# Three changes in one kernel of four layers: attention maxima turned by VectorE and sent through DRAM, the softmax division on GpSimd, the recurrence's powers computed in an earlier stage

### What is the reference?

```python
# layer 0: softmax attention, 16 heads of 64 channels, 4 sequences of 1024
q, k, v = (split_heads(x @ w) for w in (w_q, w_k, w_v))
attn = jax.nn.softmax(jnp.einsum('bnqd,bnkd->bnqk', q, k) * HEAD_DIM ** -0.5, axis=-1)
o = jnp.einsum('bnqk,bnkd->bnqd', attn, v)          # then heads joined: o
y = o @ w_proj + b_proj + x                         # "the first projection", then a layer norm

# layer 2: a diagonal complex recurrence, written as a long convolution
A_t = jnp.power(A_c[None, :], t[:, None])           # the powers, 1024 per channel
kernel = (C_c[None, :] * A_t * B_c[None, :]).T
y = convolution(u, jnp.real(kernel)) + D * u        # by FFT in the reference
```

### What does the change do?

In the wide attention VectorE transposes the merged maxima in blocks of 32 x 32 (bf16), and SyncE stores them to DRAM and reads them back as the two rows of `shift`; TensorE's transposes and VectorE's spread are gone. The maxima are looked at one unit earlier (`LEAD`), and TensorE waits for `shift` only ahead of the last pair of score matmuls. The division is done by GpSimd in four parts between its additions. The projections are issued in two halves of 64 output columns, and their order changes. The powers of the recurrence are made by VectorE in the stage of the first projection, stored to DRAM (five arrays of 512 KB) and read by the recurrence stage. The loop of the first projection is unrolled.

```diff
-    LEAD = U - 11
+    LEAD = U - 12
-    BEFORE = {0: 0, 1: 1, 3: 3, 4: 4, 5: 5}
-    Q0_STEP, SUM_STEP, TURN1_STEP, TURN0_STEP = 1, 2, 2, 6
+    BEFORE, K1_STEP = {0: 0, 1: 2, 3: 3, 4: 4, 5: 5}, 0
+    SUM_STEP, INVERT_STEP = 2, 4
+    OUT_PARTS = {(1, 4): 0, (1, 5): 1, (1, 6): 2, (1, 7): 3}
+    MAX_AT = {(U - 1 + LEAD) % U: 1, PER_HALF - 1 + LEAD: 0}
...
+            def lower(i, slot, c):
+                sp.wait_ge(max_ready, NC * i + c + 1)
+                for j in range(BLOCKS):
+                    sp.dma_start(max_d[slot, c].rearrange("a (j q) -> a j q", j=BLOCKS)[:, j, :],
+                                 nmaxT[j * BLK:j * BLK + heads * TPC, c, :]).then_inc(shift_out, DMA)
+                sp.wait_ge(shift_out, DMA * BLOCKS * (NC * i + c + 1))
+                for h in range(heads):
+                    sp.dma_start(shift[h * HD:h * HD + 1, slot, c * CH:(c + 1) * CH],
+                                 max_d[slot, c].rearrange("(h a t) q -> h a (t q)", h=heads, a=1)[h]).then_inc(shift_in[slot], DMA)
...
             def body(i, slot, first, final):        # SyncE
                 if not final:
                     sp.wait_ge(made, len(PIECES) * (i + 1))
                     load_in(i + 2, slot, w_d)
+                lower(i, slot, 1)
                 if not first:
                     factors(i - 1, 1 - slot)
+                if not final:
+                    lower(i + 1, 1 - slot, 0)
+                if not first:
                     store(i - 1, 1 - slot)
...
                         nc.gpsimd.tensor_tensor(own, before, prob[:, u % NPROB, :, :], ALU.add).then_inc(added, 1)
+                        if (c, j) in OUT_PARTS and not first:
+                            normalise(i - 1, 1 - slot, OUT_PARTS[c, j])
+
+            def normalise(i, slot, part):           # GpSimd
+                if part == 0:
+                    pool.wait_ge(inv_back, DMA * heads * (i + 1))
+                    pool.wait_ge(read_out, NC * (i + 1))
+                width = NC * CH // len(OUT_PARTS)
+                c, q = divmod(part * width, CH)
+                own = out[:, slot, c, q:q + width]
+                nc.gpsimd.tensor_tensor(own, own, invB[:, c, q:q + width], ALU.mult).then_inc(normed, 1)
...
-            def turn(i, c):
-                pe.wait_ge(merged, NC * i + c + 1)
-                nc.tensor.transpose(small[:, 0:P], nmax[:], ident[:]).then_inc(turned, 1)
...
                     for k, (px, pw) in enumerate(PARTS):
-                        last = mm(small[:], w[pw][:, slot, WHICH[what], :], xb[px][:, slot, half * CH:(half + 1) * CH],
-                                  start=(k == 0), stop=(k == 2))
+                        for h in range(heads):
+                            last = mm(small[rows_of(h), :], w[pw][:, slot, WHICH[what], rows_of(h)], xb[px][:, slot, half * CH:(half + 1) * CH],
+                                      start=(k == 0), stop=(k == 2))
...
-            def spread(i, slot, c):
-                dve.wait_ge(turned, NC * i + c + 1)
...
+                dve.wait_ge(merged, NC * i + c + 1)
                 if any_before:
-                    dve.wait_ge(turned, NC * i + c)
+                    dve.wait_ge(shift_out, DMA * BLOCKS * (NC * (i - 1) + c + 1))
+                V.transpose(nmaxT[:, c, :], nmax[:, c, :]).then_inc(max_ready, 1)
...
-            def normalise(i, slot):                 # VectorE
-                dve.wait_ge(inv_back, DMA * heads * (i + 1))
-                dve.wait_ge(read_out, NC * (i + 1))
-                V.tensor_tensor(out[:, slot, :, :], out[:, slot, :, :], invB[:], ALU.mult).then_inc(normed, 1)
...
+def residual_projection(nc, name, o_d, w, bias, s, beside):     # in place of output_projection
...
+            sp.dma_start(wt[:], w.rearrange("(k p) d -> p k d", p=P)).then_inc(consts, DMA)
+            sp.dma_start(bias_b[:], broadcast_rows(bias)).then_inc(consts, DMA)
+            for i in range(NCH):
+                if i >= 2:
+                    sp.wait_ge(projected, i - 1)
+                sp.dma_start(o[:, i % 2, :, :], ...).then_inc(o_loaded[i % 2], DMA)
+                if i == 0:
+                    job.load(sp)                    # six columns of parameters
+            job.store(sp)                           # waits for the powers, stores 2.6 MB, waits for that
...
+            job.begin(dve, nc)
+            dve.wait_ge(consts, 2 * DMA)
+            for k in range(3):
+                job.double(k)
+            for i in range(NCH):
+                take(i)                             # adds bias and the sum to s
+                if i + 3 < job.LOG:
+                    job.double(i + 3)
+                elif i + 3 == job.LOG:
+                    job.weigh()                     # four operations of 128 x 1024, then the store may start
...
             for b in range(BATCH):                  # recurrence stage, VectorE: the powers are read
-                link(V.tensor_tensor(vr[:], Er[:], u[:, b, :], ALU.mult))
+                if b == 0:
+                    dve.wait_ge(kept_in[0], DMA)
+                link(V.tensor_tensor(vr[:], Er, u[:, b, :], ALU.mult))
...
```

More of the change, by code:

```diff
@@ L277, in _ @@
                 sp.wait_ge(in_loaded[n], INS * DMA)
+            sp.wait_ge(consts, 4)
+            lower(0, 0, 0)
             iterations(sp, body)
@@ L286, in _ @@
             nc.gpsimd.memset(ones[:], 1.0).then_inc(consts, 1)
-            nc.gpsimd.memset(sel[:], SHIFT).then_inc(consts, 1)
+            nc.gpsimd.memset(sel[:], 1.0).then_inc(consts, 1)
             nc.gpsimd.memset(nmax[:], 0.0).then_inc(consts, 1)
[L289 to L293, removed]
+            nc.gpsimd.memset(shift[:], 0.0).then_inc(consts, 1)
             def body(i, slot, first, final):
@@ L312, in body @@
                         nc.gpsimd.tensor_tensor(own, before, prob[:, u % NPROB, :, :], ALU.add).then_inc(added, 1)
+                        if (c, j) in OUT_PARTS and not first:
[8 more added lines that the diff above has]
+                nc.gpsimd.tensor_tensor(own, own, invB[:, c, q:q + width], ALU.mult).then_inc(normed, 1)
             iterations(pool, body)
+            for part in range(len(OUT_PARTS)):
+                normalise(NI - 1, 1, part)
         @block.tensor
@@ L329, in scores @@
                 for n, (ks, qs) in enumerate(((hi, hi), (hi, lo), (lo, hi), (None, None))):
+                    if ks is None and t == 0:
+                        pe.wait_ge(shift_in[slot], DMA * heads * (NC * (i // 2) + c + 1))
                     for h in range(heads):
@@ L364, in project @@
                         for k, (px, pw) in enumerate(PARTS):
-                            last = mm(small[:, t * P:(t + 1) * P], xb[px][:, slot, (half * TPC + t) * P:(half * TPC + t + 1) * P],
-                                      w[pw][:, slot, WHICH[what], :], start=(k == 0), stop=(k == 2))
+                            for h in range(heads):
+                                tokens = slice((half * TPC + t) * P + h * HD, (half * TPC + t) * P + (h + 1) * HD)
+                                last = mm(small[rows_of(h), t * P:(t + 1) * P], xb[px][:, slot, tokens], w[pw][:, slot, WHICH[what], :],
+                                          start=(k == 0), stop=(k == 2))
                 else:
                     for k, (px, pw) in enumerate(PARTS):
-                        last = mm(small[:], w[pw][:, slot, WHICH[what], :], xb[px][:, slot, half * CH:(half + 1) * CH],
-                                  start=(k == 0), stop=(k == 2))
+                        for h in range(heads):
+                            last = mm(small[rows_of(h), :], w[pw][:, slot, WHICH[what], rows_of(h)], xb[px][:, slot, half * CH:(half + 1) * CH],
+                                      start=(k == 0), stop=(k == 2))
                 last.then_inc(made, 1)
@@ L409, in body @@
                         if n == 0:
[L410 to L413, removed]
+                            pe.wait_ge(v_ready, 2 * (i + 1))
+                        elif n == 3 and not first:
                             pe.wait_ge(sums_read, i)
@@ L419, in body @@
                         project(i + 1, 1 - slot, n)
-                    elif s == TURN1_STEP:
+                    weigh(i, slot, u, first)
+                    weigh(i, slot, u + 1, first)
+                    if s == K1_STEP and not final:
+                        pe.wait_ge(lo_ready, 4 * (i + 1) + 1)
+                        project(i + 1, 1 - slot, 1)
+                    elif s == SUM_STEP and not first:
                         if final:
-                            pe.wait_ge(shift_ready, NC * i + 1)
+                            pe.wait_ge(v_ready, 2 * (i + 1))
                         else:
                             pe.wait_ge(lo_ready, 4 * (i + 1) + 3)
[L425 to L435, removed]
                         total(i - 1, 1 - slot)
-            pe.wait_ge(consts, 6)
+            pe.wait_ge(consts, 4)
             for n in range(len(PIECES)):
@@ L444, in _ @@
                 project(0, 0, n)
```

(216 more changed lines are left out.)

111 lines of the change are left out of this document (18 added, 93 removed).

### What does the profiler show before the change?

One profiled execution on the slowest core, in us unless ns is written; L12 is line 12 of the kernel. 1 busy time (PEld: TensorE's weight loads), 2 busy tenths in 40 slices (PEclk: granted clock), 3 DMA queues, 4 the chain that ended last, 5 costly groups with the idle time before them and its releaser, 6 DMA issues. The chain is left out here.

```text
span 3767.8 us, 64508 instructions
## 1 busy us (share of the span) xinstructions
PE 2955.6 (78%) x20107; PEld 1304.4 (35%) x20108; DVE 2393.4 (64%) x3435; ACT 1841.0 (49%) x2929; POOL 1436.7 (38%) x984
## 2 busy tenths in 40 slices
PE   3999999999999977399943899999789320839983
PEld 1333333333333327233331222222256220626661
DVE  5666666666666641788866999999533458334533
ACT  2554555555555530244452699999734420443331
POOL 0887878778787860100000001111046206520000
PEclk9999999999999998699966899999999755969955
DMA  2011111111111115200014222122121211130012
GB/s 79 28 44 50 39 38 44 51 38 44 51 38 41 44 45 185 53 1 0 0 53 103 45 53 53 47 53 54 51 75 46 60 71 55 51 96 12 8 38 67
DMA packets 262852, 188.75 MB, mean 50 GB/s; under 512 B 145301, under 2 KB 207630, under 8 KB 261896
## 3 DMA queue, kind: packets, MB, share of 16 engines
q1 hardware_dynamic: 254216, 171.26, 16.1%
q0 software_dynamic: 8512, 16.11, 1.3%
HBM read 102.53 MB, written 64.86 MB: 44 GB/s over the span
## 5 line engine op out<-in xcount | busy, mean ns | idle before, releaser
L312 POOL TENSOR_TENSOR attn_esum<-attn_esum,attn_prob 128x1024 f32<-128x1024 f32 x384 | 905.0, 2357 | 126.2 <-ACT attn_prob L463 105.4
L523 DVE TENSOR_REDUCE attn_half_max<-attn_peek 128x2 f32<-128x1024 f32 x512 | 626.7, 1224 | 439.3 <-PE attn_peek L350 439.3
L463 ACT ACTIVATE attn_prob<-attn_score 128x1024 f32<-128x1024 f32 x512 | 512.3, 1021 | 331.6 <-PE attn_score L333 331.5
L842 DVE TENSOR_REDUCE attn_half_max<-attn_peek 128x2 f32<-128x1024 f32 x512 | 585.0, 1215 | 25.5 <-PE attn_peek L761 24.9
L825 ACT ACTIVATE attn_prob<-attn_score 128x512 f32<-128x512 f32 x1024 | 556.3, 596 | 89.2 <-PE attn_score L775 76.3
L381 PE MATMUL attn_acc<-attn_prob,attn_v 128*64 128x512 f32 x2048 | 496.1, 605 | 0.1
L791 PE MATMUL attn_acc<-attn_prob,attn_v 128*32 128x256 f32 x4096 | 332.1, 397 | 12.4 <-ACT attn_out L817 10.9
L1686 POOL DMA_INDIRECT sorted_x<-attn_sent_rows,attn_send x64 | 62.6, 978 | 571.6 <-PE attn_score L775 536.4
L761 PE MATMUL attn_peek<-attn_ke,attn_qe 48*128 48x512 bf16 x1024 | 204.5, 396 | 55.7 <-DMA attn_ke<-k 41.9
L350 PE MATMUL attn_peek<-attn_hi 64*128 64x512 f16 x1024 | 199.9, 387 | 44.9 <-DVE attn_half_max L523 44.9
L312 POOL TENSOR_TENSOR attn_esum<-attn_prob 128x1024 f32<-128x1024 f32 x64 | 150.7, 2355 | 181.7 <-ACT attn_prob L463 181.7
(11 more groups left out here) (455 smaller groups left out, 4578.2 us busy)
## 6 DMA issues: line engine op xcount, KB each, us to landing
attn_xb<-attn_x_all SPq DMA_DIRECT2D x66, 256.0 KB, 2.5
attn_invB<-inv SPq DMA_DIRECT2D x64, 256.0 KB, 4.0
o<-attn_out SPq DMA_DIRECT2D x32, 512.0 KB, 2.7
out_o<-o SPq DMA_DIRECT2D x8, 2048.0 KB, 8.9
mix_f<-picked SPq DMA_DIRECT2D x16, 512.0 KB, 7.0
experts_x<-sorted_x SPq DMA_DIRECT2D x112, 65.0 KB
attn_qe<-q SPq DMA_DIRECT2D x192, 32.0 KB
attn_ke<-k SPq DMA_DIRECT2D x192, 32.0 KB
```

The lines of the kernel that those rows point to most:

```text
L312: nc.gpsimd.tensor_tensor(own, before, prob[:, u % NPROB, :, :], ALU.add).then_inc(added, 1)
L463: nc.scalar.activation(prob[:, u % NPROB, :, :], score[:, u % 2, :, :], ACT.Exp).then_inc(exped, 1)
L523: V.tensor_reduce(half_max[:, half, :, t], peek[:], AX.X, ALU.max, negate=True).then_inc(maxed, 1)
L842: V.tensor_reduce(half_max[:, half, PAIR * pair:PAIR * (pair + 1), t], peek[:, m % NPEEK, :, :], AX.X, ALU.max, negate=True).then_inc(maxe ...
```

### How long did it take before?

| | us |
|---|---|
| median of 3 runs (lowest to highest) | 3775.47 (3769.46 to 3776.53) |
| the profiled execution | 3769.4 |
| its span | 3767.8 |
| TensorE busy, 200 to 1400 us of the span (wide attention) | 1142.49 of 1200 |
| VectorE / ScalarE / GpSimd busy in the same stretch | 767.50 / 604.35 / 962.80 |
| last matmul of the wide attention begins | 1395.80 |
| first projection: first issue, last sum ends | 1413.67, 1485.2 |
| recurrence stage: first issue, last copy ends | 3092.44, 3200.2 |

### What did the forecast say?

TensorE was taken to set the wide attention's pace; 2.8 us times 31 items gave about 87 us. 3775 - 87 + 20 - 7 = 3701, plus 3 us of prologue: 3704 us, range 3670 to 3750.

### What happened to the run time?

Faster: a run takes 1.7% less time than it did.

The changed kernel takes 3711.13 us (median of 8 runs, 3709.54 to 3713.67), the kernel before in the same sessions 3776.0 us (8 runs, 3769.46 to 3782.33). The ratio is 0.9828, 95% interval 0.9817 to 0.9839. The profiled execution took 3712.94 us with a span of 3711.4 us.

The account below looks back on a forecast made before the run.

Parts of the forecast that it names:

- a longer prologue: Ahead of the stages' work: a cost of 3 us, added at the end of the sum.
- the exchange of the maxima: Wide attention: two TensorE transposes per item go, with their busy and idle time, 1.2 us an item.
- The projections in column halves: Wide attention: keeping the value matmuls' shape saves about 0.1 us at six pieces, estimated 0.5 us an item.
- the wait of the row-maximum matmuls for VectorE: Wide attention: TensorE's wait once per item, behind the division, goes to GpSimd with it, 1.1 us an item.
- The exchange through DRAM: Wide attention: storing the maxima and reading them back takes near 6 us, hidden, barely, in about 7.5 us of schedule.
- the rival in which SyncE comes late: Wide attention: maxima wait behind divisors' transfers, TensorE stalls about 3 us an item, ending near 3795 us; slower had chance 0.07.
- the landing of the read: Exchange of the maxima through DRAM: about 1.7 us to land after 1.2 us of issue, taken from the later attention.
- The powers: Moved from recurrence stage to first projection: costs about 20 us there, only about 7 us come back.

### Why the prediction held, and which of its terms did not

**The total.** Predicted were 3704 us within 3670 to 3750, measured are 3711.1, against 3776.0 before. The total is right, but not because the sum was: the wide attention gave 59 us instead of 84 (87 less 3 for a longer prologue), and an attention that nobody edited gave 17 that the sum did not have. Without these 17 the kernel would have taken about 3728 us, still inside the range; that it came within 7 us of the number itself is luck.

**The main cause.** The wide attention is shorter by 58.9 us because TensorE, which sets its pace at the full granted clock (1.00), lost work and waits: an item takes 39.04 us instead of 41.05 (start of the third merge of the maxima to that of the last but one, 30 items). The largest part is the division. The stage ended at 1413.67 us before, at 1403.30 with the exchange of the maxima alone, at 1363.71 with the division on GpSimd as well, and at 1354.73 with the projections in halves too: 10.4, 39.6 and 9.0 us. Put back on VectorE in the changed kernel, the division costs 31.6 us: the kernel took 3742.8 us, and TensorE's wait for the row maxima rose from 29.3 to 57.9 us in that stage. The prediction gave this step 1.1 us an item, 34 us, and it held. The projections in column halves are worth 8.0 us (3719.2 us with full ones), against an estimated 16: more than half of the saving was waited for again at the maxima, 14.8 us. With the division on VectorE they took 17.5 us off the stage (1403.30 to 1385.78), so the estimate itself was sound. The exchange of the maxima, without the transposes on TensorE, gave 10.4 us alone, against 1.2 us an item, 37 us, predicted: TensorE's listed waits were 48.3 us before and 48.4 with it, because the division then came earlier in a GpSimd addition and the wait behind it grew by as much as the transposes had waited.

**The step that failed: that the wait of the row-maximum matmuls for VectorE goes to GpSimd with the division.** The wait behind the division did go, but a new one of the same size came, 29.3 us in the stage, behind the merge of the two half maxima. This merge works on 128 x 8 numbers and takes 171 ns when it reads one SBUF operand and 1709 ns when it reads two, because it then ends with GpSimd's running addition of 2.35 us: one that began at 1069.94 us ended at 1072.10, right behind the addition, which ended at 1072.08; 63 of the 64 merges ended so. Written as a reduction over one input, at the same place, it let the kernel finish in 3674.5 us, 36.6 less, and the wide attention 93.8 us earlier than before, against 84 predicted. So about what the sum counted was there. It had only counted the operations that VectorE loses and had not asked what the remaining ones wait for. The trace before showed it already: the division took 2.64 us in the mean beside the additions, and 1.22 us for the last item, when GpSimd had finished. The Trainium skill, page "GPSIMD Engine Reference", section "Specifications", says that the SBUF interfaces are shared with VectorE, with contention for VectorE instructions in a two-port mode or with two SBUF inputs; the trace agrees, with the 1709 and 171 ns beside it.

**The exchange through DRAM.** Predicted was that about 6 us hide in a schedule of 7.5. TensorE's waits show no entry for it, so this held, and the rival in which SyncE comes late did not occur. The 1.7 us for the landing of the read, a part of these 6, stand in no row.

**The powers.** Predicted was a loss of 20 us in the first projection and a gain of 7 in the recurrence stage, 13 together. Without the move the kernel took 3697.6 us, so it costs 13.5 us. By the traces the first projection grew by 18.2 us, with four operations and a store of 2.6 MB behind the last sum, 12.5 us from its end to the next stage. The recurrence stage shrank by 2.7, not 7: the estimate took GpSimd's last issue of its row scatter for the scatter's end. In the changed kernel VectorE's work there is long done, and the next stage still begins only 8.6 us after that issue; with the same tail the scatter of the kernel before ended almost together with its last copy, so VectorE's 50 us were hardly on the path.

**The term that was not in the sum.** The later attention fell from 651.5 to 634.8 us without an edit. In the kernel before, one queue loaded 38 instruction packets in that stage, after the change 7; behind the backward branch of SyncE's loop the next item's loads began 5.26 us after the read of the maxima instead of 3.50, and TensorE waited 10.6 us for keys that came late. With 58 instructions, waits that were already met, added to SyncE's program in the kernel before, and nothing else, the packets fell to 6, the stage to 634.3 us, and the kernel to 3757.2 us, 17.2 less. So the change moved SyncE's loop to a place in its code where it is not loaded again. The Trainium skill, page "Runtime: NRT & Kernel Launch", section "Instruction fetch mechanics", says that a taken branch whose target is not in the current window of instruction pages forces a DMA fetch before execution goes on; the trace agrees, with 1.76 us of delay and the 38 packets. Which place is the good one the runs don't show; they show one that is bad and several that are good.

**The sum again, as measured.** Wide attention -58.9, later attention -16.8, powers +15.5 by the traces, other stages +3.8: -56.4 between the two profiled spans, and -65 between the medians, since the profiled execution of the kernel before took 3769.4 us, the lowest of its times, against a median of 3776.0.

### What carries over to other kernels?

Before an operation is moved off an engine, look at what the operations that stay there wait for: here a VectorE operation on two SBUF inputs that met a running GpSimd addition ended only when the addition did, though it was small, and a form with one input took away 36.6 us. Work moved into an idle engine of another stage costs what stands behind that stage's last step, here 12.5 us of operations and store; it brings back only what the old stage's end really waited for, here 2.7. When a stage that nobody edited changes its time, count the instruction packets of its loops before looking for a reason in the change.

### What was not expected?

- A merge of 128 x 8 numbers on VectorE took 1.1 to 2.2 us in the wide attention (all but the first), in the mean ten times its 0.17 us, and ended each time with a GpSimd addition.
- 58 added instructions in SyncE's program made a kernel of 3774 us faster by 17.2 us.
- Moving the maxima alone made the division on VectorE slower, from 2637 to 3209 ns, only by moving the moment at which it comes.
